# Holding the other loads back until x has landed, and a new order of the first projections in a four-layer graph kernel

## The edit

Three things are moved. SyncE queues the adjacency chunks and everything behind them only once the second half of x has landed, and ScalarE does the same with the rows. The first projections get a function of their own: half 1 is transposed between the queries and the values of half 0; VectorE takes the block statistics of half 1 ahead of the normalised half 0 and its aggregates behind it, ScalarE interleaves its inverse deviations with the transposed halves, and mask 0 goes between the two halves of the queries; TensorE's wait for all later weights moves from ahead of layer 0 to behind it. The preparation of the weights moves from pass n = 0 to pass n = 3.

```diff
-PREPARE_AT = 1
+PREPARE_AT = 3
...
                 sp.dma_start(xin[:, cs], a["x"][:, cs]).then_inc(S[f"x_in{i}"], 16)
+            sp.wait_ge(S["x_in1"], 16)
             for c in range(T):
                 sp.dma_start(edge[:, c, :].bitcast(I32), a["adjT"][c * P:(c + 1) * P, :]).then_inc(adjT_in[c], 16)
...
+            def first_projections():
+
+                values = acc[:].rearrange("p i c -> p (i c)")
+                h_transposed(0, 0, slot[2])
+                pe.wait_ge(S["weights0_in"], 2 * 16)
                 for i in range(NH):
-                    h_transposed(2 * k, i, slot[2])
-                    if k == 0 and i == 0:
-                        pe.wait_ge(S["weights0_in"], 2 * 16)
-                    if k == 1 and i == 1:
+                    project_T(0, slot[0], wT[:, WK, :], i).then_inc(S["k_psum"], 1)
+                    project_T(0, slot[1], wT[:, WQ, :], i).then_inc(S["q_psum"], 1)
+                    if i == 0:
+                        h_transposed(0, 1, slot[2])
+                    last = project_rows(values, hT, wT[:, WV, :], i)
+                last.then_inc(S["v_psum"], 1)
...
-            queries_keys(0)
+            first_projections()
+            layer0()
             pe.wait_ge(S["weights_in"], n_weights)
-            layer0()
             layer1()
-            queries_keys(1)
+            queries_keys()
...
+            act.wait_ge(S["x_in1"], 16)
             act.dma_start(rows[:].rearrange("p r c -> p (r c)"),
                           a["rows"].broadcast_to((P, (A3_DST + 1) * P))).then_inc(S["rows_in"], 16)
             for i in range(NH):
                 inverse_deviation(i)
-            act.wait_ge(S["weights0_in"], 2 * 16)
+                h_transposed(0, [i], at=2)
+                if i == 0:
+                    act.wait_ge(S["weights0_in"], 2 * 16)
             for i in range(NH):
-                h_transposed(0, [i], at=2)
                 keys0(i)
...
                     if n == 0:
                         for c in range(1, MASK_AHEAD):
                             layer0_mask(c)
+                    if n == PREPARE_AT:
                         prepare_weights()
                         softplus_start()
...
-            for i in range(NH):
-                v.wait_ge(S[f"x_in{i}"], 16)
-                norm_stats(i, xin)
-            for i in range(NH):
-                norm_apply(i, hx, xin).then_inc(S["h_ready"], 1)
-            for i in range(NH):
-                queries0(i)
+            v.wait_ge(S["x_in0"], 16)
+            norm_stats(0, xin)
+            v.wait_ge(S["x_in1"], 16)
+            block_stats(1, xin)
+            norm_apply(0, hx, xin).then_inc(S["h_ready"], 1)
+            half_stats(1)
+            norm_apply(1, hx, xin).then_inc(S["h_ready"], 1)
+            queries0(0)
             layer0_mask(0)
+            queries0(1)
             values(0)
```

More of the change, by code:

```diff
@@ L460, in stack_heads, with queries_keys @@
                     mm(dst, flat[:, 0:P], parts[:, 1, cs], start=False, stop=True).then_inc(S["stack_psum"], 1)
-            def queries_keys(k):
+            def first_projections():
+                values = acc[:].rearrange("p i c -> p (i c)")
+                h_transposed(0, 0, slot[2])
+                pe.wait_ge(S["weights0_in"], 2 * 16)
                 for i in range(NH):
-                    h_transposed(2 * k, i, slot[2])
-                    if k == 0 and i == 0:
-                        pe.wait_ge(S["weights0_in"], 2 * 16)
-                    if k == 1 and i == 1:
+                    project_T(0, slot[0], wT[:, WK, :], i).then_inc(S["k_psum"], 1)
[4 more added lines that the diff above has]
+                last.then_inc(S["v_psum"], 1)
+            def queries_keys():
+                for i in range(NH):
+                    h_transposed(2, i, slot[2])
+                    if i == 1:
                         stack_heads(0, range(EARLY_HEADS, H0))
-                    project_T(2 * k, slot[0], wT[:, 4 * k + WK, :], i).then_inc(S["k_psum"], 1)
-                    project_T(2 * k, slot[1], wT[:, 4 * k + WQ, :], i).then_inc(S["q_psum"], 1)
-                    if k == 1 and i == 0:
+                    project_T(2, slot[0], wT[:, 4 + WK, :], i).then_inc(S["k_psum"], 1)
+                    project_T(2, slot[1], wT[:, 4 + WQ, :], i).then_inc(S["q_psum"], 1)
+                    if i == 0:
                         keep_clock(slot[2][:, HALF:HALF + P], WARM)
                         stack_heads(0, range(EARLY_HEADS))
-                project_values(k)
-                if k == 1:
-                    stack_heads(1)
+                project_values(1)
+                stack_heads(1)
             def layer0():
@@ L1000, in half_blocks, with block_stats, norm_stats, half_stats @@
                 return range(T) if i is None else range(i * T // 2, (i + 1) * T // 2)
-            def norm_stats(i, src):
-                ts = half_blocks(i)
-                for t in ts:
+            def block_stats(i, src):
+                for t in half_blocks(i):
                     last = v.bn_stats(bnst[:, t, :], src[:, t * P:(t + 1) * P])
                 link(last)
+            def norm_stats(i, src):
+                block_stats(i, src)
+                half_stats(i)
+            def half_stats(i):
+                ts = half_blocks(i)
                 for t in ts:
```

## The computation

```python
h = jnp.maximum(_layernorm(x, axis=-1), 0.0)
x = x + _L0_gnn_ref(h, adj, ...)
# in _L0_gnn_ref, 4 heads of 32 features:
q = x @ Wq.T + bq;  k = x @ Wk.T + bk;  v = x @ Wv.T + bv
scores = clip(q k^T / sqrt(Dh), -10, 10)
scores = where(mask == 0, -10, scores)      # mask: the adjacency matrix
attn = softmax(scores over each block of 128 keys)
out = attn @ v, summed over the blocks; then Wo, the residual, a layer norm
```

## The kernel as it stood

| what | value |
| --- | --- |
| time, median of 3 runs | 328.7 us (326.92 to 329.34) |
| the profiled execution's own time | 327.73 us |
| its span (first to last instruction, slowest core) | 325.9 us |
| spans of the 8 cores | 321.9 to 325.9 us |
| busy share of TensorE (PE), VectorE (DVE), ScalarE (ACT), GpSimd (POOL) | 83%, 76%, 64%, 45% |
| chain of work that ended last: PE, DVE, ACT, issue | 50%, 23%, 13%, 8% |
| x, 2 loads of 256 KB: median from issue to landing | 5.4 us |
| weights of layer 0, one load of 256 KB | 4.2 us |
| transposed adjacency, 8 loads of 512 KB | 13.6 us |
| rows (biases and vectors for all partitions), one load of 640 KB | 12.6 us |
| later weights, one load of 320 KB | 14.1 us |

### Profiler output for the unedited kernel

One profiled execution on the slowest core, in us unless ns is written; L12 is line 12 of the kernel. 1 busy time (PEld: TensorE's weight loads), 2 busy tenths in 40 slices (PEclk: granted clock), 3 DMA queues, 4 the chain that ended last, 5 costly groups with the idle time before them and its releaser, 6 DMA issues.

```text
span 325.9 us, 5213 instructions; the slowest of 8 cores (321.9 to 325.9 us)
## 1 busy us (share of the span) xinstructions
PE 270.4 (83%) x2001; PEld 146.1 (45%) x2009; DVE 246.7 (76%) x470; ACT 209.8 (64%) x302; POOL 145.5 (45%) x76
## 2 busy tenths in 40 slices
PE   4585998889776577978889999999999878978665
PEld 4251222113115347956657777777755312322214
DVE  1539697778996839785799888887676899999043
ACT  2213779998752379544489888888232799999602
POOL 4081355673446000007999990000000279999900
PEclk9769999999997857997999999999999979998779
DMA  7993000000001000001430000000000000000001
GB/s 154 268 329 126 2 0 3 0 0 2 0 2 50 17 0 0 2 1 56 139 130 2 2 0 2 2 3 2 2 1 0 0 0 2 0 3 0 0 2 64
DMA packets 3913, 11.15 MB, mean 34 GB/s; under 512 B 688, under 2 KB 944, under 8 KB 3888
## 3 DMA queue, kind: packets, MB, share of 16 engines
q1 hardware_dynamic: 3456, 9.90, 9.9%
q10 hardware_dynamic: 432, 0.92, 1.1%
HBM read 10.29 MB, written 0.52 MB: 33 GB/s over the span
## 4 chain that ended last, share of the span: by engine, by line
PE 50%; DVE 23%; ACT 13%; issue 8%; POOL 4%; DMA 2%; SPq 0%; DVEq 0%; ACTq 0%
PE psum L414 11%; PE psum L589 6%; PE acc L609 5%; PE psum L430 5%; POOL tiles L400 4%; ACT tiles L947 4%; DVE ring L1118 3%; ACT tiles L948 3%; PE psum L577 3%; PE acc L724 3%; PE acc L517 2%; PE acc L577 2%; DMA xin<-in_x 2%; DVE bnst L1006 2%; ACT ring L816 2%
## 5 line engine op out<-in xcount | busy, mean ns | idle before, releaser
L400 POOL TENSOR_TENSOR tiles<-tiles,edge 128x1024 f32<-128x1024 f32 x21 | 49.3, 2386 | 65.4 <-ACT tiles L948 65.4
L381 POOL TENSOR_SCALAR maskB<-v 128x1024 bf16<-128x1024 int32 x8 | 28.9, 3632 | 45.2 <-DVE hn L1031 44.8
L816 ACT ACTIVATE ring<-psum 128x1024 f32<-128x1024 f32 x32 | 32.0, 1019 | 16.3 <-PE psum L501 16.3
L724 PE MATMUL acc<-tiles,v 128*32 128x512 f32 x132 | 36.0, 690 | 4.0 <-POOL tiles L400 4.0
L1255 DVE CUSTOM_DVE_ANT_0 ring<-psum,maskB 128x1024 f32<-128x1024 f32 x32 | 38.7, 1215 | 0.0
L888 ACT ACTIVATE ring<-ring,small 128x1024 f32<-128x1024 f32 x32 | 36.5, 1142 | 2.9 <-DVE small L1255 2.9
L373 POOL TENSOR_TENSOR xs<-xs,tC 128x512 f32<-128x512 f32 x13 | 20.5, 1574 | 32.6 <-DVE tC L1128 32.5
L414 PE MATMUL psum<-ident,ring 128*128 128x128 f32 x256 | 33.4, 273 | 0.0
L414 PEld LDWEIGHTS psum<-ident,ring 128*128 128x128 f32 x256 | 29.4, 141 | 5.7 <-issue 1.8
L1357 DVE SCALAR_TENSOR_TENSOR ring<-psum,vn,edge 128x1024 f32<-128x1024 f32 x24 | 29.2, 1276 | 2.3 <-PE psum L683 1.9
L724 PE MATMUL acc<-ring,v 128*32 128x512 f32 x96 | 28.3, 755 | 2.9 <-DVE ring L1357 2.7
(11 more groups left out here) (245 smaller groups left out, 658.6 us busy)
## 6 DMA issues: line engine op xcount, KB each, us to landing
edge<-in_adjT SPq DMA_DIRECT2D x8, 512.0 KB, 13.6
v<-in_adj SPq DMA_DIRECT2D x8, 512.0 KB, 3.4
rows<-in_rows ACTq DMA_DIRECT2D x1, 640.0 KB, 12.6
xin<-in_x SPq DMA_DIRECT2D x2, 256.0 KB, 5.4
out<-xs SPq DMA_DIRECT2D x2, 256.0 KB, 2.2
wT<-in_matrices SPq DMA_DIRECT2D x1, 320.0 KB, 14.1
wT<-in_matrices ACTq DMA_DIRECT2D x1, 256.0 KB, 4.2
w<-in_L_gnn_W SPq DMA_DIRECT2D x2, 64.0 KB, 13.3
```

What stands on the lines that cost most here:

```text
L400: pool.tensor_tensor(tile, tile, edge[:, n % T, :], ALU.mult).then_inc(S["p3_pool"], 1)
L724: last = mm(sums3[32 * h:32 * h + 32, i * HALF:(i + 1) * HALF], v3[:, c, 4 * g + h, :], tile3(n, h)[:, i * HALF:(i + 1) * HALF], start=Fal ...
L816: go(ring[:, u % RING, :], slot[slot0(u)], ACT.Exp, scale=SCALE).then_inc(S["e0_done"], 1)
```

## Expected

The prediction took the first 30 us, where nothing overlaps, as what the change shortens: 3 + 3.3 + 1.1 + 1.9 - 1.5 = 7.8 us saved, reaching the end. It forecast 321 us, range 317 to 326.

## Measured

Change in run time: -1.0%.

| | before | after |
| --- | --- | --- |
| time, median of 19 runs | 328.26 us | 325.25 us |
| ratio after/before | | 0.9895, 95% interval 0.9869 to 0.9921 |
| profiled execution: its own time / span of its slowest core | 327.73 / 325.9 us | 325.57 / 323.8 us |
| spans of the 8 cores in it | 321.9 to 325.9 us | 315.1 to 323.8 us |
| mean span of the 8 cores, over 18 runs | 323.6 us | 319.2 us |

The change made the kernel faster by 1.05% by the ratio, about 3.4 us; the medians of the table lie 3.0 us apart. The range of 317 to 326 us held the time, close to its upper end, but 7.8 us had been forecast. Runs in which a whole die ran at a lower clock are left out of ratios and means. The last two lines come from the spans listed with the runs (those of before from the 18 such runs beside the first four experiments): the mean core gained 4.4 us, the slowest, which sets the time, 3.6 us.

The account below looks back on a forecast made before the run.

Parts of the forecast that it names:

- the earlier projections: Start of the kernel: with x ahead of the adjacency, first projections at about 10 instead of 12.83 us, 3 us saved.
- the wait: TensorE ahead of the first scores: the 3.30 us idle behind the last small load of later weights goes altogether.
- x sooner, the wait for the last load gone, the first scores near 18 us: First 30 us: x's second half at about 6 us, the 3.30 us wait gone, first scores near 18 us.
- 9 us sooner: First scores of layer 0, at 27.32 us before: start some 9 us sooner, near 18 us.
- the values that fill a wait: First projections: the values of half 0, about 1.1 us, fill a wait, counted as 1.1 us gained.
- The clock may stay up, count half: First projections, 12 to 20 us: sooner work may keep the clock up, about 3.8 us, half counted, 1.9 us.
- The preparation costs 1.5 us: VectorE, pass n = 3: the 2.56 us of weight preparation falls where engines are busy; 1.5 us charged.
- It should reach the end: Rest of the kernel: nothing later depends on a fixed landing time, so the 7.8 us should reach the end.
- The way to 330 us: Start: first later chunk lands near 20 us, clock stays low, masks trail loads, preparation costs full 2.56 us: 330 us.

Follow-up runs that it names:

- the first four experiments: Kernel after with x first alone 1.0046, without preparation 0.9813, without GpSimd's whole-tile operations 0.9849; kernel before with late wait and moved preparation 0.9962.

## Afterwards

### Why the prediction was right in direction and too large

Main cause of the measured 1.05%: the first scores of layer 0 start about 7.5 us sooner on the mean core, and VectorE hands about 3 us of that back in the next four passes, by work that the change moved into its way. The forecast was 7.8 us. With both such costs left out (the preparation of the weights, and GpSimd's three whole-tile operations beside the masks) the kernel took 0.9764 of the time before; with them in, 0.9895. The sum for the mean core: 7.5 us at the first scores, less 0.95 us from there to VectorE's first clip, its limiting of the first exponentials (4.14 us before, 5.09 after), less 2.4 us from there to the clip at the end of pass 3 (12.45 and 14.82 us), leaves 4.1 us; the mean span fell by 4.4 us over 18 runs. The 7.5 us are a mean over four kernels with the same start (the one after, and three that leave out one or both of the costs); their own means run from 17.8 to 19.3 us, so each term is good to some tenths of a us.

The steps that failed are four terms of the sum. The first scores gained 1.8 us less than forecast, since the earlier projections and the clock were each over-counted by more than 1 us and the wait under-counted by 0.8; the preparation cost 0.9 us more than its 1.5; the masks beside GpSimd, 0.95 us, were put at nothing; and the slowest core, whose time counts, gained 0.8 us less than the mean one. The 7.8 us less these 4.45 leave 3.35 us, and about 3.4 were measured.

- *x sooner, the wait for the last load gone, the first scores near 18 us.* Right: 17.8 us on the mean core of the profile after, 18.8 us over the four kernels with this start; in part by luck, since its terms erred both ways. That it takes both halves, the prediction did not say: with the early x and the new order alone TensorE stood up to 11 us for the last load and the kernel took 1.0046 of the time before; with the late wait alone it took 0.9962, and with the new order added to that, but the loads not held back, 0.9960.
- *9 us sooner.* Too large by 1.8 us of the 9.3 us summed. The terms were read off core 0 of the profile before, whose scores started at 27.32 us; the mean core started at 26.25 us (24.98 to 27.45 us), and the new start varies from 16.1 to 19.9 us by core. On the mean core the projections started 1.8 us sooner (12.68 and 10.88 us) and not 3; TensorE's idle time ahead of the scores fell by 4.1 us (4.2 to 0.1) and not 3.3; the clock gave 0.8 us and not 1.9; 0.8 us are left for the values that fill a wait, put at 1.1.
- *The clock may stay up, count half.* Counted at 1.9 us, measured at 0.8: the four projection records of half 0 took 3.59 us on the mean core before and 3.29 us over the four kernels with the new start, those of half 1 2.43 and 1.95 us. In the profile after alone, four of eight cores ran half 0 in 1.95 us and four in 3.48 to 3.75 us, as the count had it; in the profiles of the three others one core of 24 ran it that fast. And core 0, on which the term was read, was one of only two cores that ran half 1 in 3.78 us before; the other six took 1.98 us already, so little was left to gain there.
- *The preparation costs 1.5 us.* This is the term that was mis-sized most surely: from the first clip to the clip at the end of pass 3 it cost 2.4 us, and leaving it out moved the ratio from 0.9895 to 0.9813, 2.7 us. The prediction let 1.1 of 2.56 us disappear in VectorE's idle time, and about that much did (3.68 less 2.4 is 1.3 us). What it had wrong is the length, taken from pass 0: in pass 3 it takes 3.68 us on core 2's chain, because one of its products waits beside a GpSimd addition, on all eight cores for 1.40 us in place of 0.28. No run moved that addition away. Nor did a run keep the preparation in pass 0 with the rest of the change, where it would have had to wait: the last of its weights lands at 25.1 to 27.5 us, and the first clip starts at 22.9 us on the mean core. Whether moving it paid is not shown.
- *What the sum left out.* Masks 1 and 2, which VectorE makes just ahead of its first clip. Before, GpSimd's ReLU and additions were over or nearly so when they came (1.28 us for both on core 0, 2.05 us on the mean core), and TensorE was waiting for a load anyway. After, the projections end while GpSimd is still at it, and the masks take 3.8 to 4.3 us. With GpSimd's work left out they took 1.28 us and the ratio was 0.9849.
- *It should reach the end.* Right for a core: between the end of pass 3 and the residual in pass 12 nothing more is lost (5.2 us sooner at both). But the time is that of the slowest core, which lay 2.9 us over the mean before and 3.7 us after, so 0.8 us more is gone. Why the spread grew stays open. That cores which start the scores late are late to the end explains it in part at most: start and end correlate at 0.72 in the profile after and 0.06 in that of before, but also at 0.74 in a kernel where the scores still wait for the last load, and at only 0.25 with the loads issued at once, where the slowest core lies 4.6 us over the mean. Core 2, 5.9 us over the mean in the profile after, was 2.9 us late at the residual and lost another 3.0 us behind it.
- *The way to 330 us.* It did not come. The price of the preparation in it, the full 2.56 us, was nearly right; the masks did not trail the loads, whose first chunk landed at 11.0 us on core 0 and at 13.9 us on core 2, and not near 20. On the mean core the second half of x was there 1.3 us sooner (7.74 us before, 6.45 us over the four kernels with the new start), and with the loads issued at once the kernel took 0.9960, so holding them back was worth 0.65%.

### What to carry to other kernels

When a wait that covers several engines is taken away, go through what ran in its shadow: it now stands beside, or in front of, the work that starts sooner, and its price must be taken from the new neighbours and not from its old place. Undo each half of a combined change by itself: here two halves whose separate effects add up to nothing made 1% together, because the loads that were held back landed late for a wait that the other half took away. Where the metric is the slowest of eight cores, read the start and the length of a stage on all of them, and in more than one profile, and not on the core that the page happens to show: the clock term looked nearly right by the cores of one profile and was less than half its size over four.

### What the runs showed of the hardware

VectorE beside GpSimd. On core 0 of the kernel after one mask took 0.68 us alone and another, of the same shape, 2.84 us beside GpSimd, and a product of 128x128 elements that took 0.28 us took 1.40 us:

```profile
30.82 0.28 DVE L1103 TENSOR_TENSOR pair<-w,rows 128x128 f32<-128x128 f32 x1
30.99 1.28 POOL L374 TENSOR_TENSOR xs<-xs,tC 128x512 f32<-128x512 f32 x1 [5.45 <-DVE tC L1149]
31.02 1.40 DVE L1104 TENSOR_TENSOR pair<-w,rows 128x128 f32<-128x128 f32 x1
```

The product begins behind GpSimd's addition and ends at 32.42 us, 0.15 us after the addition's end at 32.27 us; so it does on all eight cores. The Trainium skill (SBUF — State Buffer, section "SBUF: two separate sides") states that the port pair that both engines share is an exclusive lock and "not a bandwidth split": a VectorE operation with two inputs from SBUF, as this product is, that comes second to a GpSimd operation that reads SBUF waits for its whole instruction. The trace agrees: the 1.12 us that the product takes longer are about what was left of the 1.28 us addition.

TensorE's speed at the first projections. On core 2 of the kernel after the four records of half 0 took 3.75 us and on core 0 1.95 us, while the granted clock of both stands at 1.00, the level of 2.4 GHz, in the windows from 8 to 16 us. Here the durations told of a half-speed stretch that the granted clock did not show; on core 0 of the kernel before the same 3.75 us stood beside 0.51. What sets it was not tried.

The last small load, of 0.5 KB, lands 12.7 us after its issue on core 2 of the kernel after: it is queued behind the 4 MB of the adjacency matrix, whose last chunk lands at 24.64 us and the small load at 26.64 us, so a wait for it was a wait for all of them.
